# Memory stage of a macaron layer: inverse roots by ScalarE's Abs_reciprocal_sqrt and one Newton step on VectorE

### What does this kernel compute?

```python
def _layernorm(x, axis=-1, eps=1e-05):
    m = jnp.mean(x, axis=axis, keepdims=True)
    v = jnp.var(x, axis=axis, keepdims=True)
    return (x - m) / jnp.sqrt(v + eps)

def memory(x, Wk, bk, Wv, bv, ln_g, ln_b, Wo, bo):
    keys = (x @ Wk.T + bk).reshape(B, L, 64, 4)
    knorm = jnp.linalg.norm(keys, axis=-1, keepdims=True)
    keys = keys / jnp.maximum(knorm, 1e-12)
    values = (x @ Wv.T + bv).reshape(B, L, 64, 4)
    memory = jnp.cumsum(quat_mul(values, keys), axis=1)
    retrieved = quat_mul(memory, quat_conj(keys)).reshape(B, L, D)
    retrieved = retrieved / jnp.sqrt(positions)[None, :, None]
    mu = jnp.mean(retrieved, axis=-1, keepdims=True)
    var = jnp.var(retrieved, axis=-1, keepdims=True)
    normed = (retrieved - mu) / jnp.sqrt(var + 1e-5) * ln_g + ln_b
    return x + (normed @ Wo.T + bo)

x = x + 0.5 * ffn(_layernorm(x))
x = x + memory(_layernorm(x))
x = x + 0.5 * ffn(_layernorm(x))
```

### Which lines change?

In the memory stage and in the layer norm of the second feed-forward stage ScalarE computes y = Abs_reciprocal_sqrt(a) in place of Sqrt(a), and then h = Square(y * sqrt(0.5)), which is y*y/2. VectorE computes c = a*h and (1.5 - c)*y, one Newton step, in place of RECIPROCAL. The first feed-forward stage keeps square root and RECIPROCAL. The table that is loaded by hand ahead of the memory stage is that of Abs_reciprocal_sqrt. The diff, without the tile and semaphore declarations and the renamed callers:

```diff
...
                 for f in range(FC):
                     nc.vector.tensor_tensor(wo_centred[:, f, :], wo_centred[:, f, :], v_flat[:, 3 * D:4 * D], ALU.subtract).then_inc(mem_ready, 1)
 
+            def corrected(dst, check, root):
+
+                return nc.vector.scalar_tensor_tensor(dst, check, 1.5, root, ALU.subtract, ALU.mult, reverse0=True)
+
             def ffn(stage):
                 e = ffn_sems[stage]
 
...
                 def scales_by_root(b):
 
                     dve.wait_ge(e["var_done"], b + 1)
-                    nc.vector.reciprocal(rstd[:, b, :], f_std[:, b, :]).then_inc(e["rstd_done"], 1)
+                    if stage == 0:
+                        nc.vector.reciprocal(rstd[:, b, :], f_std[:, b, :]).then_inc(e["rstd_done"], 1)
+                    else:
+                        nc.vector.scalar_tensor_tensor(f_check[:, b, :], mv[:, b, :, 1], LN_EPS, f_half[:, b, :],
+                                                       ALU.add, ALU.mult).then_inc(e["check_done"], 1)
+                        dve.wait_ge(e["check_done"], b + 1)
+                        corrected(rstd[:, b, :], f_check[:, b, :], f_std[:, b, :]).then_inc(e["rstd_done"], 1)
                     dve.wait_ge(e["rstd_done"], b + 1)
                     nc.vector.scalar_tensor_tensor(shift[:, b, :], mv[:, b, :, 0], -1.0, rstd[:, b, :],
                                                    ALU.mult, ALU.mult).then_inc(e["shift_done"], 1)
...
                     if n == 0:
                         dve.wait_ge(m["x_power_done"], 1)
                     else:
-                        dve.wait_ge(m["x_std_done"], n)
-                        nc.vector.reciprocal(x_rstd[:, :, first:end], x_std[:, :, first:end]).then_inc(m["x_rstd_done"], 1)
+                        dve.wait_ge(m["x_half_done"], n)
+                        nc.vector.tensor_tensor(x_check[:, :, first:end], x_var[:, :, first:end], x_half[:, :, first:end],
+                                                ALU.mult).then_inc(m["x_check_done"], 1)
+                        dve.wait_ge(m["x_check_done"], n)
+                        corrected(x_rstd[:, :, first:end], x_check[:, :, first:end],
+                                  x_root[:, :, first:end]).then_inc(m["x_rstd_done"], 1)
                         dve.wait_ge(m["x_rstd_done"], n)
                     nc.vector.scalar_tensor_tensor(x_shift[:, :, first:end], x_moments[:, :, first:end, 0], -1.0,
                                                    x_rstd[:, :, first:end], ALU.mult, ALU.mult).then_inc(m["x_scales_done"], 1)
...
                     last.then_inc(m["mv_done"], 1)
 
                 def ln_inverse(j, b):
-                    dve.wait_ge(m["std_done"], 2 * j + b + 1)
-                    nc.vector.reciprocal(n_rstd[:, b, :], n_std[:, b, :]).then_inc(m["rstd_done"], 1)
+                    s = 2 * j + b
+                    dve.wait_ge(m["n_half_done"], s + 1)
+                    for i in range(2):
+                        last = nc.vector.scalar_tensor_tensor(n_check[:, b, i:i + 1], n_mv[:, b, i, 1:2], eps_pos[:, bass.ds(j * 2 + i, 1)],
+                                                              n_half[:, b, i:i + 1], ALU.add, ALU.mult)
+                    last.then_inc(m["n_check_done"], 1)
+                    dve.wait_ge(m["n_check_done"], s + 1)
+                    corrected(n_rstd[:, b, :], n_check[:, b, :], n_root[:, b, :]).then_inc(m["rstd_done"], 1)
 
                 def own_stats(j, b):
                     dve.wait_ge(m["st_done"], 2 * (2 * j + b) + 2)
...
 
                 def key_inverse(j, b):
                     s = 2 * j + b
-                    dve.wait_ge(m["knorm_done"], s + 1)
+                    dve.wait_ge(m["k_half_done"], s + 1)
+                    nc.vector.scalar_tensor_tensor(k_check[:, :, :], above[:, :, :], NORM_EPS ** 2, k_half[:, :, :],
+                                                   ALU.add, ALU.mult).then_inc(m["k_check_done"], 1)
+                    dve.wait_ge(m["k_check_done"], s + 1)
                     need(dve, m["khat_done"], s)
-                    nc.vector.reciprocal(kinv[:, :, :], knorm[:, :, :]).then_inc(m["kinv_done"], 1)
+                    corrected(kinv[:, :, :], k_check[:, :, :], k_root[:, :, :]).then_inc(m["kinv_done"], 1)
 
                 def key_unit(j, b):
                     s = 2 * j + b
...
 
                 def root(b):
                     act.wait_ge(e["stats_done"], b + 1)
-                    nc.scalar.activation(f_std[:, b, :], mv[:, b, :, 1], ACT.Sqrt, bias=eps_tile[:, 0:1]).then_inc(e["var_done"], 1)
+                    if stage == 0:
+                        nc.scalar.activation(f_std[:, b, :], mv[:, b, :, 1], ACT.Sqrt, bias=eps_tile[:, 0:1]).then_inc(e["var_done"], 1)
+                        return
+                    nc.scalar.activation(f_std[:, b, :], mv[:, b, :, 1], ACT.Abs_reciprocal_sqrt,
+                                         bias=eps_tile[:, 0:1]).then_inc(e["root_done"], 1)
+                    act.wait_ge(e["root_done"], b + 1)
+                    nc.scalar.activation(f_half[:, b, :], f_std[:, b, :], ACT.Square, scale=ROOT_HALF).then_inc(e["var_done"], 1)
 
                 def early_normalize():
                     act.wait_ge(e["shift_done"], 1)
...
                     (early_normalize, second_normalize, first_relus)
 
             def mem():
-                def x_std_of(n, first, end):
+                def x_roots(n, first, end):
                     act.wait_ge(m["x_var_done"], n + 2)
-                    nc.scalar.activation(x_std[:, :, first:end], x_var[:, :, first:end], ACT.Sqrt).then_inc(m["x_std_done"], 1)
-
-                def std(j, b):
-                    act.wait_ge(m["mv_done"], 2 * j + b + 1)
+                    nc.scalar.activation(x_root[:, :, first:end], x_var[:, :, first:end],
+                                         ACT.Abs_reciprocal_sqrt).then_inc(m["x_root_done"], 1)
+                    act.wait_ge(m["x_root_done"], n + 1)
+                    nc.scalar.activation(x_half[:, :, first:end], x_root[:, :, first:end], ACT.Square,
+                                         scale=ROOT_HALF).then_inc(m["x_half_done"], 1)
+
+                def roots(j, b):
+                    s = 2 * j + b
+                    act.wait_ge(m["mv_done"], s + 1)
                     for i in range(2):
-                        last = nc.scalar.activation(n_std[:, b, i:i + 1], n_mv[:, b, i, 1:2], ACT.Sqrt,
+                        last = nc.scalar.activation(n_root[:, b, i:i + 1], n_mv[:, b, i, 1:2], ACT.Abs_reciprocal_sqrt,
                                                     bias=eps_pos[:, bass.ds(j * 2 + i, 1)])
-                    last.then_inc(m["std_done"], 1)
+                    last.then_inc(m["n_root_done"], 1)
+                    act.wait_ge(m["n_root_done"], s + 1)
+                    nc.scalar.activation(n_half[:, b, :], n_root[:, b, :], ACT.Square, scale=ROOT_HALF).then_inc(m["n_half_done"], 1)
 
                 def normalize(j, b):
                     s = 2 * j + b
...
                     nc.scalar.activation(ksq[:, :, :, :].rearrange("p t n c -> p t c n"), keys.rearrange("p t (c n) -> p t c n", n=Q),
                                          ACT.Square).then_inc(m["ksq_done"], 1)
 
-                def key_norm(j, b):
+                def key_root(j, b):
                     s = 2 * j + b
 
                     act.wait_ge(m["ksum_done"], s + 1)
+                    need(act, m["k_check_done"], s)
                     nc.scalar.activation(above[:, :, :], ksum[:, :, :], ACT.Relu, bias=minus_least[:, :]).then_inc(m["above_done"], 1)
                     act.wait_ge(m["above_done"], s + 1)
                     need(act, m["kinv_done"], s)
-                    nc.scalar.activation(knorm[:, :, :], above[:, :, :], ACT.Sqrt, bias=least[:, :]).then_inc(m["knorm_done"], 1)
+                    nc.scalar.activation(k_root[:, :, :], above[:, :, :], ACT.Abs_reciprocal_sqrt,
+                                         bias=least[:, :]).then_inc(m["k_root_done"], 1)
+                    act.wait_ge(m["k_root_done"], s + 1)
+                    nc.scalar.activation(k_half[:, :, :], k_root[:, :, :], ACT.Square, scale=ROOT_HALF).then_inc(m["k_half_done"], 1)
 
                 def ret_normalize(j, b):
                     s = 2 * j + b
...
                 def first_keys():
                     keep_moments(NJ - 1, 0)
                     normalize(0, 1)
-                    load_table(ACT.Sqrt)
+                    load_table(ACT.Abs_reciprocal_sqrt)
                     key_square(0, 0)
-                    key_norm(0, 0)
-                    x_std_of(0, CT, NT - CT)
+                    key_root(0, 0)
+                    x_roots(0, CT, NT - CT)
                     act.wait_ge(m["x_gain_done"], 1)
                     add_normalized(0, 0)
                     normalize(1, 0)
                     evict_xT(0, 1)
                     add_normalized(0, 1)
                     key_square(0, 1)
```

(35 more changed lines are left out.)

### What did one profiled run look like?

One profiled execution on the slowest core, in us unless ns is written; L12 is line 12 of the kernel. 1 busy time (PEld: TensorE's weight loads), 2 busy tenths in 40 slices (PEclk: granted clock), 3 DMA queues, 4 the chain that ended last, 5 costly groups with the idle time before them and its releaser, 6 DMA issues.

```text
span 634.8 us, 11820 instructions
## 1 busy us (share of the span) xinstructions
PE 610.9 (96%) x3285; PEld 514.8 (81%) x3285; DVE 561.3 (88%) x1160; ACT 467.2 (74%) x858; POOL 530.9 (84%) x616
## 2 busy tenths in 40 slices
PE   6999999999987999999999999998989999999997
PEld 4888998989976777787787778787768988898996
DVE  6899999998868999999999999998989878787773
ACT  5677676777576888888888888887557767777662
POOL 1599889897747999999999999998847998888863
PEclk8999999999998999999999999998999999999999
DMA  7740000000000000000000000000001021010221
GB/s 242 255 135 1 1 2 0 0 0 2 2 0 1 1 2 1 1 2 0 0 0 0 0 0 0 0 0 2 0 2 35 33 67 68 33 66 33 67 68 66
DMA packets 19284, 18.79 MB, mean 30 GB/s; under 512 B 1328, under 2 KB 19248, under 8 KB 19248
## 3 DMA queue, kind: packets, MB, share of 16 engines
q1 hardware_dynamic: 19248, 18.36, 8.9%
HBM read 9.97 MB, written 8.39 MB: 29 GB/s over the span
## 4 chain that ended last, share of the span: by engine, by line
POOL 25%; PE 24%; issue 18%; DVE 2%; ACT 1%; POOLq 0%; DVEq 0%
PE bank L1309 12%; PE bank L1357 8%; POOL rhalf L295 7%; POOL ret L302 6%; POOL kact L284 5%; POOL bhalf L277 4%; PE bank L1330 2%; POOL bhalf L275 1%; POOL rhalf L293 1%; PE bank L1493 1%; POOL xk_lo L309 0%; DVE diff L415 0%; ACT xn L837 0%; ACT normed L1005 0%; PE bank L1482 0%
## 5 line engine op out<-in xcount | busy, mean ns | idle before, releaser
L1437 PE MATMUL bank<-wkv,m_xnT 128*128 128x256 f32 x480 | 117.1, 387 | 4.6 <-ACT m_xnT L966 4.6
L1357 PE MATMUL bank<-wffn,kact 128*128 128x256 f32 x512 | 116.3, 380 | 1.4 <-DVE kact L433 1.4
L1437 PEld LDWEIGHTS bank<-wkv,m_xnT 128*128 128x128 f32 x480 | 89.5, 191 | 26.4 <-ACT m_xnT L966 10.8
L1357 PEld LDWEIGHTS bank<-wffn,kact 128*128 128x128 f32 x512 | 95.0, 190 | 13.8 <-DVE kact L433 1.9
L309 POOL TENSOR_TENSOR xk_lo<-xk,xk_hi 128x1024 fp32r<-128x1024 f32 x30 | 71.1, 2370 | 40.1 <-ACT xk_hi L853 40.1
L1173 POOL TENSOR_TENSOR res<-res,gating_buffers 128x1024 f32 (+1 forms) x31 | 74.7, 2411 | 13.7 <-DVE gating_buffers L440 13.5
L654 DVE TENSOR_TENSOR xn<-bank,khat 128x1024 f32<-128x1024 f32 x64 | 77.7, 1215 | 1.3
L654 DVE TENSOR_TENSOR gating_buffers<-bank,khat 128x1024 f32<-128x1024 f32 x64 | 77.3, 1209 | 1.4 <-PE bank L1466 1.4
L1166 POOL TENSOR_TENSOR xr_lo<-xr,xr_hi 128x1024 fp32r<-128x1024 f32 x30 | 71.1, 2371 | 1.3
L1493 PE MATMUL bank<-wo_centred,normedT 128*128 128x256 f32 x256 | 67.0, 391 | 4.8 <-DVE res L693 2.2
L1309 PE MATMUL bank<-wffn_hi,xr_hi 128*128 128x256 f32 x240 | 67.5, 281 | 0.0
(11 more groups left out here) (144 smaller groups left out, 1603.6 us busy)
## 6 DMA issues: line engine op xcount, KB each, us to landing
res<-x SPq DMA_DIRECT2D x15, 512.0 KB, 4.3
out<-res SPq DMA_DIRECT2D x15, 512.0 KB, 2.9
res<-x SPq DMA_DIRECT2D x2, 256.0 KB, 3.3
out<-res SPq DMA_DIRECT2D x2, 256.0 KB, 2.1
wffn<-w_k SPq DMA_DIRECT2D x1, 256.0 KB, 4.5
wffn<-w_r SPq DMA_DIRECT2D x1, 256.0 KB, 5.7
wo<-w_o SPq DMA_DIRECT2D x1, 256.0 KB, 5.9
wffn<-w_v SPq DMA_DIRECT2D x1, 256.0 KB, 6.2
```

The source lines that it names most:

```text
L1357: last = nc.tensor.matmul(dst[:, i, :], x[:, f, i * P:(i + 1) * P], wffn[:, w, f, :], start=f == 0, stop=f == FC - 1)
L1437: last = nc.tensor.matmul(dst[:, i, :], m_xnT[:, f, i * P:(i + 1) * P], wkv[:, f, col:col + D], start=False, stop=f == FC - 1, skip_group_ ...
```

### How long did it take before?

| | |
|---|---|
| Time, median of 3 runs | 635.78 us |
| Span of the profiled execution | 634.8 us |
| Busy over the span: TensorE, VectorE, ScalarE, GpSimd | 610.9, 561.3, 467.2, 530.9 us |
| Busy from 295 to 325 us (30 us of the memory stage): TensorE, VectorE, ScalarE, GpSimd | 29.84, 29.34, 25.80, 29.16 us |
| Granted clock of TensorE from 295 to 325 us | 1.00 |
| From one `retrieve` of a kind to the next of its kind (303.61 to 312.06 us) | 8.45 us |

### Did it help?

The kernel now needs 9.5% more time.

The changed kernel takes 695.76 us (median of 4 runs, 694.85 to 696.98) against 635.77 us for the kernel before on the same chip: a ratio of 1.0948, 95% interval 1.0933 to 1.0964. It is 60.0 us slower, 1.9 us for each of the 32 steps of the memory stage.

The account below looks back on a forecast made before the run. The prediction took VectorE's own list to bound the memory stage: 0.33 us saved and 0.27 lost, about 0.05 net a step, 1.6 over 32 steps; 635.8 - 1.6 + 0.8 = 635.0 us, range 631.5 to 639.0.

Parts of the forecast that it names:

- VectorE's list bounds the stage: Steady memory stage: VectorE has no idle time in its 8.45 us step, so its own list counts, if ScalarE arrives in time.
- The layer norm's three small instructions: VectorE, memory stage: two checks, their wait and the correction need 0.35 us against a 0.08 us RECIPROCAL slot, 0.27 lost.
- The price of 0.16 us for one: VectorE: price taken for one small instruction, from a `scalar_tensor_tensor` of four elements.
- the keys' pair: VectorE, memory stage: two 128x128 instructions at 0.65 us in all replace the 0.98 us RECIPROCAL of `kinv`, 0.33 saved.
- the forecast 0.29: VectorE: one 128x128 instruction priced at 0.16 us plus a quarter of what 512 elements add.
- ScalarE's additions would eat its idle time almost entirely: ScalarE gains a 128x128 Square and a small one, 0.68 us, of the 0.76 us idle before the copy awaiting `khat`.
- The way to slower that the prediction named: `normed` 0.65 us later, TensorE slips, key squares late: 0.1 us more a step, 639 us; slower by over 0.2%: 0.27.
- the results of ScalarE are ready in time for VectorE: Memory stage: ScalarE's results reach VectorE in time because the 1.20 us product stands between.
- The sum itself: Memory stage net: about 0.05 us saved a step, 1.6 us over 32 steps.
- The 0.8 us that the edges of the stage were to give back: Edges of the memory stage, where the chain is exposed: some 0.8 us of the 1.6 us saving is lost again.
- the sign: Whole kernel: slightly faster, 635.0 from 635.8 us; chances faster by over 0.2% 0.37, within 0.36, slower 0.27.

### Why was the prediction wrong?

The main cause of the 60 us: in each of the 32 steps of the memory stage VectorE got five instructions whose two tensor inputs both lie in SBUF, and such an instruction, started beside a GpSimd addition (0.73 us, one following the other), waits until that addition has ended. Two one-element instructions a step, put into the kernel before, cost 33 us when both of their inputs lay in SBUF (667.86 against 634.69) and 2.4 us when one input lay in PSUM (637.05), with nothing else changed between the two. The Trainium skill has the rule, SBUF — State Buffer, section "Who interferes with whom": a VectorE instruction with two SBUF inputs contends with a GpSimd instruction that reads SBUF, over ports that are an exclusive lock. The traces agree for VectorE's side: in the changed kernel the correction of two elements took 0.65 us and ended at 335.69 with an addition that ended at 335.68. GpSimd's side lost little: its additions took 0.73 to 0.82 us.

Point by point:

- **That VectorE's list bounds the stage: right.** VectorE was busy for 29.34 of 30 us, and what was added to its list came out in the step: 1.91 us more in the list, 1.95 us more in the step.
- **The layer norm's three small instructions (two checks and the correction), priced at 0.35 us against 0.08 for the RECIPROCAL: this step failed.** They held 1.91 us. The price of 0.16 us for one was read at 470.12 us, where GpSimd's last addition had ended at 466.06; the stage where it was to be used has GpSimd busy for 29.2 of 30 us. The term was 0.27 us a step and measured 1.83. With one RECIPROCAL put back for the three alone, the kernel took 648.25 us, 13.6 above the kernel before: 46.4 of the 60 us came back. That is less than 32 times 1.83, because the keys' pair then cost more.
- **The keys' pair, priced at 0.65 us against 0.98: this term failed too.** It held 1.06 us in the changed kernel, so the gain of 0.33 us was a loss of 0.08, and GpSimd had nothing to do just there only because the layer norm's delay had held it up. With that delay gone (the RECIPROCAL put back for the layer norm) the pair cost more, 1.30 us in the mean against 1.02 for the RECIPROCAL of the keys. The price for one instruction was right where GpSimd is idle (0.28 us for the check, against the forecast 0.29).
- **That ScalarE's additions would eat its idle time almost entirely: not what held.** They were smaller than feared (0.31 and 0.20 us, against 0.40 and 0.25), and ScalarE idled 1.90 us ahead of the copy that waits for the unit keys `khat`, where it had idled 0.76. With all of them kept and only the layer norm's small VectorE instructions taken back, 46.4 us came back, and ScalarE still idled ahead of that copy, 12.7 us in 20 steps against 16.8 us in 21 before. The way to slower that the prediction named, 0.1 us a step through late transposes on TensorE, was thus the wrong one as well.
- **That the results of ScalarE are ready in time for VectorE: right** in the steady part, where VectorE does not wait for ScalarE ahead of any new instruction.
- **The sum itself:** 0.33 less 0.27 is 0.06 us a step and not 0.05, 1.9 us in place of 1.6. The 0.8 us that the edges of the stage were to give back had no row behind them, and no run here measures them. Neither matters beside 60 us.

The trace of the kernel before held the sign. Of the few `scalar_tensor_tensor` with both inputs in SBUF, one lay beside a long GpSimd subtraction. These are the timelines of VectorE and of GpSimd in the kernel before:

```profile
167.81 1.90 DVE L601 SCALAR_TENSOR_TENSOR x_shift<-x_moments,x_rstd 128x8 f32<-128x8 f32 x1
```

```profile
167.32 2.37 POOL L1166 TENSOR_TENSOR xr_lo<-xr,xr_hi 128x1024 fp32r<-128x1024 f32 x1
```

Eight elements take 1.90 us, and both end at 169.7. In the lines view, kept apart by shape, this was a mean of 1098 ns for two instructions of 128x8, against a median of 163 ns for 128x4 elsewhere: two prices for one form, of which the prediction took the low one. VectorE's large products don't show the effect, as they read one input from PSUM; RECIPROCAL, the norm's statistics and the reduction have one tensor input. So the kernel before had nothing of the kind in its loop, and the change put in five.

With one input of each of the layer norm's three small instructions moved to PSUM they held 0.46 us, and the kernel took 663.61 us. Not tried: the keys' pair with an input in PSUM. Whether the change would pay without contention is thus open; as an estimate from the slots it would be 0.46 - 0.08 = 0.38 us a step more for the layer norm and, at the forecast 0.65 us, 0.33 less for the keys, about nothing.

### What carries over to other kernels?

Before adding a VectorE instruction, look where its tensor inputs lie and what GpSimd does at that time: with both inputs in SBUF, here, its price was not its size but mostly the rest of the GpSimd instruction beside it, about half a microsecond for one element, once per instruction. Such time counts as busy, so no list of waits shows it; a small operation with a mean several times that of its neighbours, or a minimum and median far apart (205 and 621 ns for the checks), does. Take the price of an instruction from a stretch where the other engines are as busy as where it shall run, and if the second input is small and ScalarE makes it, let ScalarE write it to PSUM.

### What did the runs show of the hardware?

- Where GpSimd's additions follow one another, each small VectorE instruction ended with one addition and the next one with the next addition: the cost comes once per instruction, whether it depends on the one before it or not (two independent one-element ones took 678 ns each in the mean). One 128x128 instruction among those of the steady steps got in only behind the fourth addition in a row and took 2.54 us, in the kernel with the layer norm's inputs in PSUM; why is open.
- The cost to GpSimd is small: an addition beside or right behind a VectorE pass of 128x128 takes 0.77 to 0.82 us in place of 0.73. GpSimd's idle time in these stretches is waiting for VectorE's products.
- A `tensor_scalar` with a single SBUF input waited in the same way. In the kernel before, VectorE's timeline and GpSimd's:

```profile
207.46 0.77 DVE L605 TENSOR_SCALAR x_gain<-x_rstd 128x8 f32<-128x8 f32 x1
```

```profile
207.47 0.73 POOL L293 TENSOR_TENSOR rhalf<-gating_buffers 128x256 f32<-128x256 f32 x1
```

It ends at 208.23 and the addition at 208.20, for eight elements; the RECIPROCAL of the same eight (0.14 us, at 207.06) ran through beside another addition. The Trainium skill (SBUF — State Buffer, section "Who interferes with whom") counts `tensor_scalar` among the operations that can take the shared ports when they run in a two-port mode; this one row agrees.
- ScalarE's Abs_reciprocal_sqrt costs what its Sqrt did, 0.40 us for 128x128, and Square 0.31 us.
